# All final sums of token results and x1 on VectorE, none on GpSimd

### What is the reference?

```python
x = x + attn(layernorm(x))          # (8, 512, 128)
t = layernorm(x)
probs = softmax(t @ Wr + br)        # 16 experts
topv, topi = top_k(probs, 2)
gate = sum(one_hot(topi, 16) * topv[..., None], axis=-2)
h = relu(einsum('bsd,edh->bseh', t, W1) + b1)
y = einsum('bseh,ehm->bsem', h, W2) + b2
x = x + einsum('bse,bsem->bsm', gate, y)
```

### Which lines change?

The three pairs of sums that GpSimd makes go to VectorE, which makes all eight in the order of n. Loads, stores and their semaphores stay as they are.

```diff
-    POOL_ADDS = range(0, B, 3)
...
-            for n in POOL_ADDS:
-                pool.wait_ge(s_fin[n], 16)
-                pool.tensor_tensor(fin[:, n, :, 0, :], fin[:, n, :, 0, :], fin[:, n, :, 1, :], ALU.add).then_inc(s_f1[n], 1)
-                pool.wait_ge(s_f1[n], 1)
-                pool.wait_ge(s_x1d, 16 * B)
-                pool.tensor_tensor(x1[:, NT * n:NT * n + NT, :], x1[:, NT * n:NT * n + NT, :], fin[:, n, :, 0, :], ALU.add).then_inc(s_f2[n], 1)
...
             for n in range(B):
-                if n in POOL_ADDS:
-                    continue
                 dve.wait_ge(s_fin[n], 16)
                 dve.tensor_tensor(fin[:, n, :, 0, :], fin[:, n, :, 0, :], fin[:, n, :, 1, :], ALU.add).then_inc(s_f1[n], 1)
                 dve.wait_ge(s_f1[n], 1)
                 dve.wait_ge(s_x1d, 16 * B)
                 dve.tensor_tensor(x1[:, NT * n:NT * n + NT, :], x1[:, NT * n:NT * n + NT, :], fin[:, n, :, 0, :], ALU.add).then_inc(s_f2[n], 1)
```

### What did one profiled run look like?

The page is one execution under the profiler, slowest core; times in us unless marked ns, Lnnn a source line. Parts: engine busy times, 40 slices in busy tenths (PEclk is TensorE's granted clock), DMA queues, the critical chain, the costliest instruction groups (busy, mean ns, idle before and its releaser), DMA issues.

```text
span 636.9 us, 15725 instructions
## 1 busy us (share of the span) xinstructions
PE 508.8 (80%) x4293; PEld 345.0 (54%) x4326; DVE 450.0 (71%) x1450; ACT 378.9 (59%) x915; POOL 352.8 (55%) x529
## 2 busy tenths in 40 slices
PE   2158999999898998998999987320999999999930
PEld 0024555455454454454554542210899999999920
DVE  4438868879779779688698771544477777677736
ACT  4405876886877877877867777110455555555510
POOL 7203444655865956948748758435144455444543
PEclk9999999999999999999999999555799999999975
DMA  2343444344343343443775004634122222222138
GB/s 81 99 115 95 126 118 106 113 99 128 93 130 104 109 122 94 119 109 102 210 217 182 18 11 128 224 109 110 43 61 60 66 61 69 57 62 63 50 119 277
DMA packets 61939, 67.86 MB, mean 107 GB/s; under 512 B 8402, under 2 KB 52245, under 8 KB 59456
## 3 DMA queue, kind: packets, MB, share of 16 engines
q1 hardware_dynamic: 56128, 58.22, 32.6%
q0 software_dynamic: 4608, 8.47, 4.1%
q10 hardware_dynamic: 1152, 0.53, 0.4%
HBM read 44.63 MB, written 21.12 MB: 103 GB/s over the span
## 4 chain that ended last, share of the span: by engine, by line
PE 40%; DVE 19%; POOL 12%; issue 12%; DMA 9%; ACT 4%; DVEq 2%; SPq 1%; POOLq 0%; ACTq 0%
PE pU L862 7%; PE pO L832 6%; PE pU L980 5%; PE pS L848 5%; DMA result_rows<-yg,ydest 5%; PE pS L990 5%; POOL routed_rows L633 4%; POOL pr L590 3%; DVE nmax L1051 3%; PE pM L823 3%; PE pM L910 2%; PE pU L866 2%; POOL rstd L600 2%; DVE nmax L1053 2%; PE pM L914 1%
## 5 line engine op out<-in xcount | busy, mean ns | idle before, releaser
L691 ACT ACTIVATE pr<-pS 128x512 f32<-128x512 f32 (+1 forms) x352 | 185.0, 556 | 61.8 <-PE pS L848 59.4
L862 PE MATMUL pU<-ks,qs 96*128 96x512 bf16 (+3 forms) x512 | 116.1, 308 | 27.0 <-DMA ks<-k_parts 17.3
L647 POOL DMA_INDIRECT result_rows<-yg,ydest x80 | 78.9, 987 | 93.2 <-ACT yg L781 79.4
L590 POOL TENSOR_SCALAR_AFFINE_SELECT pr<-pr 128x512 f32<-128x512 f32 x128 | 81.0, 638 | 58.9 <-ACT pr L691 55.2
L848 PE MATMUL pS<-qs,ks 128*128 128x256 bf16 (+3 forms) x480 | 102.0, 294 | 8.8 <-ACT pr L691 8.4
L1051 DVE TENSOR_REDUCE nmax<-pU 128x2 f32<-128x1024 f32 x64 | 78.1, 1220 | 37.4 <-PE pU L866 25.1
L862 PEld LDWEIGHTS pU<-ks,qs 96*128 96x128 bf16 x512 | 45.4, 99 | 86.4 <-DVE nmax L1051 21.6
L832 PE MATMUL pO<-pr,va 128*9 128x512 f32 (+3 forms) x1024 | 87.1, 434 | 6.1 <-POOL pr L590 1.7
L633 POOL DMA_INDIRECT routed_rows<-rows,dest x64 | 64.6, 1010 | 46.8 <-DVE res_row L1172 30.3
L990 PE MATMUL pS<-qs,xnT 128*128 x640 | 85.9, 278 | 0.1
L866 PE MATMUL pU<-maskneg,identb 128*128 128x256 bf16 (+1 forms) x320 | 82.3, 257 | 0.0
(11 more groups left out here) (168 smaller groups left out, 849.4 us busy)
## 6 DMA issues: line engine op xcount, KB each, us to landing
ks<-k_parts SPq DMA_DIRECT2D x48, 192.0 KB
qs<-q_parts SPq DMA_DIRECT2D x16, 384.0 KB
xg<-routed_rows SPq DMA_DIRECT2D x80, 65.0 KB, 1.8
w1s<-L_ffn_W SPq DMA_DIRECT2D x4, 1024.0 KB, 7.3
ks<-result_rows SPq DMA_DIRECT2D x8, 512.0 KB, 6.8
q_parts<-parts SPq DMA_DIRECT2D x16, 192.0 KB, 2.8
k_parts<-parts SPq DMA_DIRECT2D x16, 192.0 KB, 2.8
qs<-q_parts SPq DMA_DIRECT2D x16, 192.0 KB
```

The costliest lines, as they stand in the source:

```text
L590: pool.affine_select(out=diag, in_=diag, compare_op=ALU.is_ge, fill=0.0, base=0, pattern=[[0, G], [1, P]], channel_multiplier=-1).then_inc ...
L647: pool.indirect_dma_start(results[:, :], bass.IndirectOffsetOnAxis(ap=ydest[q][:, 0:1], axis=0), yg[q % 2][:, :], None, bounds_check=2 * B ...
L691: act.activation(prob_of[kb][:, h:h + nh, :], pS[:, (g + i) % 2, 0:nh * QN[kb]].rearrange("p (h q) -> p h q", h=nh), ACT.Exp, scale=SCALE) ...
L862: pe.matmul(dst, qs[0:MROW, p1, h, qt * P:(qt + 1) * P], ks[0:MROW, p1, h, 0:(qt + 1) * P], start=start, stop=False, skip_group_check=True)
```

### What were the times without the change?

| what | before |
|---|---|
| measured, median of 3 | 639.4 us |
| the profiled execution: own time, span | 638.7 us, 636.9 us |
| last `result_rows` store issued, landed | 612.0 us, 614.14 us |
| first and last load of `fin` issued by SyncE | the eight lie in 614.2 to 621.0 us |
| sums on GpSimd, three pairs | 618.10 to 629.41 us |
| sums on VectorE, five pairs | 619.45 to 631.29 us |
| first and last store of `out` issued | 621.0 us, 631.3 us |
| data moved in 612 to 637 us | 6.29 MB |

### What did the forecast say?

The prediction took the DMA queue to bound the end: all stores at 347 GB/s need 6.05 us from 627.0 us, ending near 633.1 instead of 633.7 us, plus an unchanged 3 us wait; 638.8 us, range 637.4 to 640.2 us.

### Did it help?

The kernel needs nearly the same time, 0.44% less.

The changed kernel takes 636.6 us (median of eight, 636.18 to 637.27) against 639.3 us before (637.99 to 641.4, eight runs of the same comparison): a ratio of 0.9956 with a 95% interval of 0.9943 to 0.9969, or 2.7 us faster. The forecast was 638.8 us, with a chance of 0.86 for no change beyond 0.3%. The profiled execution took 636.18 us, its span 634.4 us.

A forecast was written before the change was run, and what follows sets the result against it.

The forecast's parts named there:

- The step that failed: After the last store's transfer: the wait for its completion, some 3 us to the span's end, stays.
- the end is bound by the DMA queue: In the last 19 us the DMA queue, not the sums, sets the end, near 633.7 us before the change.
- VectorE's sums would take 0.69 us each once GpSimd is idle: Final sums: VectorE alone needs 1.42 us for each sequence; all eight end near 629.5 us, against 631.3 us before.
- the 0.68 us sum at 621.88 us: VectorE sum amid loads, taken as beside an idle GpSimd; cited against loads being what makes VectorE sums long.
- little of this would reach the end: Of the 1.8 us by which the sums end earlier, little reaches the end, because stores queue behind loads either way.
- The hole in the queue's rate: Slices 29 to 34, at 192 to 325 GB/s as the last three stores come late; closing it gains about 0.6 us.
- The way to slower: Loads writing SBUF make VectorE sums long: sixteen at 1.7 us, kernel about 653 us; slower overall had chance 0.04.

### Why was the prediction wrong?

The main cause of the 2.7 us: GpSimd's program ends with a drain that takes 7.3 us from when it is reached, and before the change it was reached only after GpSimd's last sum, at 629.4 us, and was over at 636.7 us, 2.6 us after SyncE had seen the last store complete at 634.1 us. The change lets GpSimd end at 613.3 us, with the drain hidden under the loads and stores. With the change whole and one 0.21 us memset put late on GpSimd, the kernel took 639.15 us again; with a late wait and no work at all, 639.3 us; and with only the last of the three pairs of sums moved, 636.3 us, the whole gain.

- The step that failed: that some 3 us from the last transfer to the span's end were the wait for the last store's completion, and would stay. The trace of before has the transfers over at about 633.7 us and SyncE past that wait 0.4 us later, at 634.1 us. The span ended at 636.9 us, 2.8 us behind that; in the changed kernel, where GpSimd's drain is over 14 us earlier, this last stretch takes 0.4 us. The other 2.4 us were GpSimd's drain. It lay outside the sum, because only the engines' work and the DMA were read, and not the sequencers' last instructions.
- That the end is bound by the DMA queue held for the data alone. The queue moved data up to about 633.7 us, but the span ended 3 us later, and what ended it was another engine.
- That VectorE's sums would take 0.69 us each once GpSimd is idle, and that the last would end near 629.5 us, was right: sixteen at 0.69 us, the last over at 629.35 us. Some of the closeness is chance, as the first load was issued 0.3 us later in that trace; from the first load the last sum ended after 14.9 us where 15.3 us was forecast, as a sequence took 1.37 us and not 1.42. One row was also misread: the 0.68 us sum at 621.88 us, taken as beside an idle GpSimd, had a sum of GpSimd start at 622.17 us, and that one grew, to 1.51 us. The sums of 0.68 and 0.69 us from 629.88 us, with GpSimd's last sum over at 629.41 us, bear the reading out.
- That little of this would reach the end, since stores queue behind the loads, was right in kind. The hole in the queue's rate closed, and SyncE had its last store 0.4 us earlier, counted from the first load (19.5 against 19.9 us), where 0.6 us was expected. While the drain ends later, this is worth nothing: with the first two pairs moved SyncE had its last store as early, and the time stayed. The two terms give the shift of the span on this count: 2.4 + 0.4 = 2.8 us, from 22.7 to 19.9 us.
- The way to slower, that loads and not GpSimd make a sum of VectorE long, did not come about: all sixteen sums ran beside loads or stores.
- The mutual slowing of the two engines' sums was real, but not the main cause. With only the first two of GpSimd's three pairs moved, twelve sums of VectorE ran at 0.69 us, the last sum ended 1.3 us earlier on the same count, and the kernel took 639.35 us, no less than before. With only the last pair moved the slowing stayed for the first two pairs, and the whole gain came.

### What carries over to other kernels?

In these traces an engine's program is over only when its drain is, so the end of a kernel is to be read from the last instructions of every sequencer, not from the last work or the last transfer. Where transfers end well before the span does, look for what runs between the two. Here GpSimd wants its last instruction, even a wait, some 7.3 us ahead of the last store's completion: it may share the early part of the last stage, and should leave the final pieces to VectorE.

### What did the runs show of the hardware that was not expected?

- GpSimd's drain at the end took 7.3 us from the end of its last instruction in all six traces, be that an indirect DMA, a sum, a memset or a bare wait (7.26 us as recorded with the wait). VectorE's drain was over 0.04 us after its last sum (0.73 us from the issue of a 0.69 us sum), SyncE's drain took 7 to 13 ns, and GpSimd's own drain at the start of the program 0.18 us. What makes the one at the end so long was not tried.
- The view of waits names a wrong engine here. For SyncE in the kernel before, from 612 us (what waited, for what: us in total, times, longest; SPq and PEq are the sequencers of SyncE and TensorE):

```profile
SPq L126 <- PEq L126: 2.6, 1, 2.6
SPq L126 <- DMA out<-x: 2.4, 1, 2.4
```

  TensorE's own drain was over near 610 us. The wait is for several engines, and GpSimd's drain, which ends at 636.7 us, is what ends just before it does.
- A sum of VectorE that starts during one of GpSimd takes 1.63 to 1.79 us instead of 0.69 us, and the slowing goes both ways: with the last pair alone moved, a GpSimd sum that started 0.01 us after one of VectorE took 1.81 us, where the one before it, with VectorE idle, took 1.26 us. Which of the two is slowed goes by which starts first. In the kernel before, this GpSimd sum started 0.02 us ahead of VectorE's and took no longer than one beside an idle VectorE (1.25 us at 618.10 us):

```profile
619.43 1.26 POOL L659 TENSOR_TENSOR x<-x,ks 128x512 f32<-128x512 f32 x1
619.45 1.79 DVE L1296 TENSOR_TENSOR ks<-ks 128x512 f32<-128x512 f32 x1 [9.22 <-DMA ks<-result_rows]
```

  The Trainium skill, in "SBUF — State Buffer", section "SBUF: two separate sides", says that the port pair shared by VectorE and GpSimd is an exclusive lock, and that whichever starts first, a VectorE operation with two SBUF inputs or a GpSimd operation that reads SBUF, keeps it for the whole instruction. The traces agree: all nine VectorE sums that started during one of GpSimd ended 0.54 to 0.56 us after it, and the 0.55 us added to the GpSimd sum of 1.81 us is most of the 0.69 us that VectorE's sum ran.
